# Attention interleaved with its maxima: the place of each step read from a table, and value products carried across batches

**Trace summary.** How to read it: one execution, slowest core, us unless ns; L and a number is a source line. 1 busy time by engine, 2 the same in 40 slices (tenths; PEclk the granted TensorE clock), 3 DMA queues, 4 the chain that set the end, 5 groups by cost and what they waited for, 6 DMA issues and landing times.

```text
span 763.0 us, 15337 instructions
## 1 busy us (share of the span) xinstructions
PE 676.8 (89%) x5199; PEld 341.9 (45%) x5199; DVE 542.5 (71%) x1248; ACT 500.7 (66%) x1182; POOL 257.0 (34%) x340
## 2 busy tenths in 40 slices
PE   3668899999999998999999989999998989898793
PEld 2244334333333433444334434343443325888793
DVE  6969766887866787777667878778877802797553
ACT  1422577766768876667877676867576788666572
POOL 2006609200201843513129334120261300456643
PEclk9956899999999999999999999999999999999997
DMA  8377542333321250614304324326131463532510
GB/s 223 138 241 258 201 138 70 127 108 105 119 64 64 71 180 10 202 34 162 119 18 132 120 86 128 115 102 168 38 103 44 169 206 107 164 100 77 157 35 11
DMA packets 56213, 89.88 MB, mean 118 GB/s; under 512 B 11025, under 2 KB 26925, under 8 KB 55880
## 3 DMA queue, kind: packets, MB, share of 16 engines
q1 hardware_dynamic: 50484, 79.01, 33.2%
q0 software_dynamic: 3392, 7.90, 2.9%
q10 hardware_dynamic: 2260, 2.00, 0.9%
HBM read 50.07 MB, written 36.86 MB: 114 GB/s over the span
## 4 chain that ended last, share of the span: by engine, by line
PE 53%; DVE 17%; ACT 11%; DMA 6%; issue 6%; SPq 3%; ACTq 1%; POOL 1%; DVEq 0%; POOLq 0%
PE PS L1259 15%; PE PS L1219 12%; PE PS L1285 11%; ACT arenaA L1041 7%; DVE PS L1704 5%; PE PS L1347 3%; DVE block_max L1711 3%; PE PS L1336 3%; ACT arenaB L958 2%; PE PS L1289 2%; SPq L395 2%; DVE arenaB L1382 2%; PE PS L1224 1%; DMA arenaB<-r_den 1%; DVE arenaA L1382 1%
## 5 line engine op out<-in xcount | busy, mean ns | idle before, releaser
L1041 ACT ACTIVATE arenaA<-PS 128x512 f32<-128x512 f32 (+3 forms) x768 | 332.3, 497 | 142.8 <-PE PS L1289 97.1
L1704 DVE CUSTOM_DVE_ANT_0 PS<-PS,mask 128x1024 f32<-128x1024 f32 (+3 forms) x256 | 261.4, 1035 | 87.9 <-PE PS L1219 84.8
L1285 PE MATMUL PS<-arenaA 99*128 99x512 bf16 (+3 forms) x768 | 221.3, 332 | 14.6 <-ACT arenaA L1041 11.6
L1219 PE MATMUL PS<-arenaA 96*128 96x512 bf16 (+3 forms) x768 | 200.1, 337 | 19.8 <-DVE block_max L1711 7.9
L1285 PEld LDWEIGHTS PS<-arenaA 99*128 99x128 bf16 x768 | 71.5, 97 | 202.1 <-ACT arenaA L1041 143.1
L1259 PE MATMUL PS<-arenaA,Vs 128*9 128x512 f32 (+3 forms) x1536 | 158.3, 488 | 0.0
L1711 DVE TENSOR_REDUCE block_max<-PS 128x8 f32<-128x1024 f32 (+1 forms) x96 | 100.3, 1045 | 29.6 <-PE PS L1224 27.8
L1219 PEld LDWEIGHTS PS<-arenaA 96*128 96x128 bf16 x768 | 66.9, 100 | 84.8 <-DVE maxima L1704 28.2
L1289 PE MATMUL PS<-after,identb 128*128 128x128 bf16 x512 | 104.3, 221 | 0.0
L857 POOL DMA_INDIRECT out_dram<-arenaA x46 | 46.8, 1018 | 79.6 <-DVE arenaA L1382 76.7
L1090 ACT ACTIVATE arenaA<-PS,b1p 128x128 f32<-128x128 f32 x184 | 53.0, 375 | 26.1 <-PE PS L1336 26.0
(11 more groups left out here) (220 smaller groups left out, 686.9 us busy)
## 6 DMA issues: line engine op xcount, KB each, us to landing
arenaA<-k_parts SPq DMA_DIRECT2D x96, 128.0 KB, 2.7
arenaA<-q_parts SPq DMA_DIRECT2D x93, 128.0 KB, 2.6
o_raw<-OT SPq DMA_DIRECT2D x32, 256.0 KB, 2.0
arenaA<-by_expert SPq DMA_DIRECT2D x31, 192.5 KB, 3.1
q_parts<-arenaB SPq DMA_DIRECT2D x18, 256.0 KB, 3.4
k_parts<-arenaB SPq DMA_DIRECT2D x18, 256.0 KB, 4.3
arenaA<-in_L_ffn_W_dram SPq DMA_DIRECT2D x2, 2048.0 KB, 10.7
w_turned<-arenaA SPq DMA_DIRECT2D x2, 2048.0 KB, 6.9
```

Source lines behind the costliest of these rows:

```text
L1041: a.activation(PT[:, u % EB, h, off:HALF], PS[:, 4 + n % SB_, off:HALF], ACT.Exp).then_inc(exp_ok, 1)
L1219: last = mm(PS[:, place + c0 // HALF, at:at + c1 - c0], SQ(g, h)[0:KROWS, t * P:(t + 1) * P], SK(g, h)[0:KROWS, c0:c1], start=(at == 0), s ...
L1285: last = mm(bank[:, off:HALF], SK(g, h)[0:MROWS, kb * P:(kb + 1) * P], SQ(g, h)[0:MROWS, qc * HALF + off:(qc + 1) * HALF], start=True, sto ...
L1704: v.tensor_tensor_reduce(out=src, in0=src, in1=mask[:, S - n:S], scale=1.0, scalar=-3e38, op0=ALU.add, op1=ALU.max, accum_out=maxima[:, pl ...
```

**Timings so far.**

| | before |
|---|---|
| time, median of 3 runs | 765.58 us (764.19 to 767.05) |
| span of the profiled execution | 763.0 us |
| TensorE busy (matmul) | 676.8 us, 89% |
| VectorE busy | 542.5 us, 71% |
| ScalarE busy | 500.7 us, 66% |
| GpSimd busy | 257.0 us, 34% |
| chain that ended last, by engine | TensorE 53%, VectorE 17%, ScalarE 11%, DMA 6% |

**Reference program.**

```python
h = _layernorm(x) * (1 + ca) + sa
scores = jnp.einsum('bhid,bhjd->bhij', Q, K) / scale
QJ = jnp.einsum('bhid,hde->bhie', jnp.tanh(Q), J_attn)
scores = scores + lambda_attn * jnp.einsum('bhie,bhje->bhij', QJ, jnp.tanh(K))
scores = jnp.where(causal, -jnp.inf, scores)
out = jnp.einsum('bhij,bhjd->bhid', jax.nn.softmax(scores, axis=-1), V)
x = x + ga * (out.transpose(0, 2, 1, 3).reshape(B, S, D) @ Wo.T + bo)
h = _layernorm(x) * (1 + cb) + sb
expert = jnp.argmax(feats @ centroids.T, axis=1)      # feats: h as rows
alpha = sigmoid(sum(feats * centroids[expert]))
x = x + gb * (alpha * sublayer[expert](feats) + (1 - alpha) * feats)
```

**Modification.** The places of all steps but VectorE's own are read from a table, one tuple for each group of each body; the order of the steps stays, and a step of VectorE alone takes the place of the step ahead of it. The costs and the pace go. ScalarE's sigmoid gets a fixed unit. The list of units whose value products are outstanding is made once and not once per batch, so the last two units' products of a batch are issued behind units of the next batch; the copy of their sums moves likewise to the second unit of the next batch.

```diff
-        LEAD = -1400
...
-        BEST_IN = dict(middle=2, last=1)
-
-        def schedule(prep, post, last):
+        SIGMOID_IN = dict(middle=(2, 9), last=(1, 9))
+
+        PLACES = dict(
+            first=(
+                (1, 1, 5, 5, 7, 10, 16, 16, 18, 18, 19, 21, 21, 23, 23, 25, 25, 27, 28, 28, 31, 31, 32, 33, 36, 36, 39, 39, 39, 41, 41, 44, 46),
+                (0, 1, 4, 4, 8, 10, 12, 13, 16, 18, 20, 23, 24, 26, 29, 30, 33, 34, 35, 36, 40, 41, 46),
+                (2, 2, 4, 6, 8, 10, 12, 14, 17, 21, 25, 26, 28, 29, 32, 33, 36, 38, 39, 40, 42, 45, 45),
+                (1, 1, 5, 6, 8, 11, 14, 14, 17, 21, 24, 26, 28, 31, 32, 32, 36, 38, 39, 40, 41, 44, 44)),
+            middle=(
+                (1, 4, 5, 8, 9, 14, 16, 16, 18, 19, 20, 21, 24, 24, 24, 26, 26, 27, 28, 28, 31, 32, 34, 35, 36, 36, 39, 39, 39, 41, 42, 44, 46),
+                (0, 5, 8, 9, 12, 12, 16, 16, 19, 23, 24, 26, 27, 28, 29, 31, 32, 35, 37, 38, 39, 41, 42, 45, 46),
+                (1, 3, 3, 4, 6, 6, 8, 10, 12, 13, 17, 18, 21, 21, 24, 25, 25, 27, 29, 29, 34, 35, 36, 42, 44, 46),
+                (0, 1, 3, 4, 4, 7, 9, 10, 12, 18, 20, 22, 25, 26, 28, 29, 33, 36, 37, 39, 40, 41, 46, 46)),
+            last=(
+                (2, 10, 10, 14, 16, 19, 23, 26, 27, 28, 29, 29, 31, 32, 32, 35, 36, 38, 39, 39, 40, 42, 47, 47, 47),
+                (0, 5, 8, 10, 12, 12, 16, 17, 20, 21, 24, 26, 26, 27, 28, 31, 32, 32, 34, 36, 37, 39, 42, 43, 44, 46),
+                (0, 1, 3, 4, 5, 7, 7, 10, 12, 17, 20, 22, 24, 26, 29, 30, 33, 37),
+                ()))
+
+        def schedule(body, prep, post, last):
...
-                cost = [item_cost(g, m, kind, k, prep) for m, (kind, _, k) in enumerate(seq)]
-                early = 0.82 if last and g == NG - 2 else 1.0
-                pace = early * (sum(SLOT_COST) + sum(c[1] for c in cost)) / max(1, sum(c[0] for c in cost))
-                slots, clock, m = [], 0, 0
-                for i in range(NU * HG):
-                    clock += SLOT_COST[i]
-                    while m < len(seq) and (sum(c[0] for c in cost[:m]) * pace <= clock + LEAD or i == NU * HG - 1):
-                        clock += cost[m][1]
-                        slots.append(i)
-                        m += 1
+                places, slots = list(PLACES[body][g]), []
+                for kind, _, k in seq:
+                    slots.append(places.pop(0) if kind != "D" else slots[-1] if slots else 0)
+                assert not places and slots == sorted(slots)
...
-                        if u == LAG - 1 and g:
-                            evacuate(b, g - 1, 1)
+                        if u == LAG - 1 and b * NG + g:
+                            before = b * NG + g - 1
+                            evacuate(before // NG, before % NG, 1)
                 if body == "last":
                     begin_tiles()
-                evacuate(b, NG - 1, 1)
+                    evacuate(b, NG - 1, 1)
...
+            trail = []
+
             def attention(b, body):
-                trail = []
...
-                        trail.append((g, u))
+                        trail.append((b, g, u))
                         if len(trail) > LAG:
-                            products(b, *trail.pop(0))
-                for g, u in trail:
-                    products(b, g, u)
+                            products(*trail.pop(0))
...
+            for unit in trail:
+                products(*unit)
```

More of the change, by code:

```diff
@@ L225, in build @@
                 [("m", 1, 0), ("m", 1, 1), ("T", 0, 0)] + [("m", 1, k) for k in range(2, EARLY)]
-        SLOT_COST = [70 * (kb >= 4 * qc) + (HALF - max(0, kb - 4 * qc) * P) * 0.87 for qc, kb in UNITS for h in range(HG)]
         POST = ("O0", "O1", "H0", "H1", "S", "C")
-        LEAD = -1400
         NEWTON = 3
@@ L289, in schedule @@
             return groups, n
-        BODIES = dict(first=schedule(True, STATS_AT, False), middle=schedule(True, POST_AT, False), last=schedule(False, POST_LAST, True))
+        BODIES = dict(first=schedule("first", True, STATS_AT, False), middle=schedule("middle", True, POST_AT, False), last=schedule("last", False, POST_LAST, True))
         N0 = len(FIRST)
@@ L983, in act_steps @@
                 if body != "first":
-                    g = BEST_IN[body]
-                    steps.setdefault((g, min(NU - 1, unit_of(body, g, "D", ("best", 0)))), []).append((3, sigmoid, -1))
+                    steps.setdefault(SIGMOID_IN[body], []).append((3, sigmoid, -1))
                     for name, which in (("x", (norm_x0, norm_x1)), ("h", (norm_h0, norm_h1))):
```

**Outcome.** The kernel now needs 2.7% less time.

The changed kernel takes 745.71 us (median of 4 runs, 744.87 to 746.55) against 766.32 us for the kernel before in the same runs: a ratio of 0.9726, 95% interval 0.9692 to 0.9761. That is 20.6 us less.

What follows compares the result with a forecast made beforehand. The prediction took the order in which TensorE meets its waits to set the pace, with no engine full. It summed 765.6 - 3.5 - 5 = 757 us, with 8 chances in 10 between 745 and 767.

Steps and rivals of the forecast that it cites:

- The carried products win 3.5 us at three borders: At each of three batch borders, value products carried behind later score tiles win 1 to 1.5 us, about 3.5 us.
- The hole of 3.15 us: ScalarE's gap at a batch border, 363.03 to 366.18; value products ahead of the first score tile take 1.48 us.
- slower case: Bunched earlier places meet unfreed VectorE banks, 40 us of waits grow a quarter, denominators lag: about 772 us; slower: 0.12.
- What sets the pace is the order in which TensorE meets its waits: Maxima chunks waiting in TensorE for VectorE's bank hold up score tiles and exponentials; 7.1 and 2.9 us in batch 1.
- no engine is full: In two middle-batch groups of 36 us, VectorE works 29.43 and 27.13 us, ScalarE 24.46 and 25.48.
- An eighth of the waits for VectorE, 5 us: New places remove an eighth of some 40 us of waits for VectorE over four batches, 5 us; the weakest term.

**Why the prediction was right about the direction and wrong about the size.**

The prediction said 757 us, 9 us less, as the sum of two terms: 3.5 us at the borders between batches by carrying the value products over, and 5 us from an eighth fewer waits of TensorE for VectorE by the new places. The kernel became 20.6 us faster.

**The main cause.** Attention runs in groups of four heads of a batch; a place is one of the 48 score tiles of a group, behind which TensorE is given another step. Most of these steps are chunks, the scores of the next group that VectorE reduces to maxima; TensorE then turns the maxima (the transpose), and four chunks are left behind that. The gain comes from the new places, and mainly from those of the steps ahead of the transpose. With the table alone, without carried products, the kernel took 743.87 us, as little as the changed one. With the new places up to the transpose, the old ones behind it and the products carried it took 750.77 us, against 768.03 us with all old places and the products carried. What falls is the time in which TensorE has no matmul under way in attention: 32.2 us before, 16.0 after, 21.3 with only the places ahead of the transpose new, 34.9 with the carry alone, 36.2 with only the last four chunks of each group moved. What ended the longer stops of its matmuls in attention, first before and then after the change (total us, times, longest; L1285 and L1284 are score tiles, L1219 and L1217 chunks):

```profile
PE PS L1285 <- ACT arenaA L1041: 11.6, 27, 1.1
PE PS L1219 <- DVE block_max L1711: 6.0, 11, 0.8
PE PS L1219 <- DVE maxima L1704: 4.3, 14, 0.5
```

```profile
PE PS L1284 <- ACT arenaA L1038: 4.1, 12, 0.6
...
PE PS L1217 <- DVE maxima L1703: 2.5, 9, 0.5
PE PS L1217 <- DVE mrow L1381: 2.1, 2, 2.0
PE PS L1217 <- DVE block_max L1710: 0.8, 1, 0.8
```

With the smaller rows, the stops for ScalarE fell from 14.8 to 4.3 us and those for VectorE from 13.1 to 8.7: 14.9 of the 16.2 us of stall, 10.5 of them ScalarE's. And it is TensorE's time that counts: about 46 us of matmuls added to the kernel before cost 21.5 us of attention, 28.5 us of ScalarE's time 6.2 us, 22.9 us of VectorE's time 2.1 us.

How a place takes a stall away can be read in the third group of batch 1. TensorE's timeline before, the score tiles ahead of which it stood still in the first 8 us of the group, and a chunk between two of them:

```profile
299.95 0.34 PE L1285 MATMUL PS<-arenaA 99*128 99x384 bf16 x1 [0.73 <-ACT arenaA L1041]
300.12 0.22 PE L1289 MATMUL PS<-after,identb 128*128 128x128 bf16 x1
300.18 0.49 PE L1219 MATMUL PS<-arenaA 96*128 96x512 bf16 x2
...
303.48 0.28 PE L1285 MATMUL PS<-arenaA 99*128 99x256 bf16 x1 [0.55 <-ACT arenaA L1041]
...
304.24 0.28 PE L1285 MATMUL PS<-arenaA 99*128 99x256 bf16 x1 [0.42 <-ACT arenaA L1041]
```

ScalarE at that time, in the same kernel:

```profile
297.78 1.64 ACT L958 ACTIVATE arenaB<-X,ln 128x128 f32<-128x128 f32 x4
299.32 2.21 ACT L1041 ACTIVATE arenaA<-PS 128x512 f32<-128x512 f32 x5
301.38 1.66 ACT L958 ACTIVATE arenaB<-X,ln 128x128 f32<-128x128 f32 x4
```

ScalarE norms rows here, for 1.64 and 1.66 us, and the exponentials that would free a bank of scores wait behind that. The score tile at 299.95 stands 0.73 us for them, and the chunk behind it, at 300.18, which needs nothing from ScalarE, starts only after it; VectorE's last reduction ahead of it had ended at 298.67, so its bank was free. The Trainium skill, page "PSUM — Partial Sum Buffer", section "Engine vs sequencer instructions", states that matmuls start and complete in program order; this trace agrees, since no chunk overtakes a waiting score tile. Behind the first chunk, the table puts this group's next ones at places 3, 3, 4, 6, 6, 8, 10 where they stood at 4, 5, 7, 9, 12, 16, 18. In the changed kernel the longest stop in the first 8 us of this group is one at a chunk:

```profile
292.48 0.50 PE L1217 MATMUL PS<-arenaA 96*128 96x512 bf16 x2 [0.23 <-DVE maxima L1703]
```

ScalarE norms for as long as before, but TensorE does chunks meanwhile that it would have had to do later, and the group's later part is the shorter for it: 36.1 us became 33.0. With the new places in only three groups of this kind (and the products carried) each of these groups won what it won with new places ahead of the transpose everywhere, 0.8 to 2.6 us, and the kernel took 761.68 us against 768.03 with the carry alone. TensorE's stops for ScalarE in attention fell from 16.3 to 10.1 us by it, those for VectorE only from 15.0 to 14.0.

**"The carried products win 3.5 us at three borders": wrong, they win nothing.** The hole of 3.15 us was real, and 0.79 us of each went. But the sums are copied out later, and the last batch's first group became 4.2 us longer, where VectorE waits for the denominators' transfers. With the carry alone the kernel took 768.03 us against 766.09, and with all the change but the carry 743.87 against 745.71. The prediction named this delay, but only for its slower case.

**"What sets the pace is the order in which TensorE meets its waits": right.** The claim that no engine is full was right for VectorE and ScalarE, whose added work mostly vanished in their waits. For TensorE it was right only in part, as about half of the added matmuls' time showed up.

**"An eighth of the waits for VectorE, 5 us": the step that failed.** It took one kind of wait, that of a chunk's weight load for a bank that VectorE holds, for the whole price of the order. Those waits did fall by about an eighth, from 34.1 to 29.9 us over attention (10.0 to 8.4 in batch 1); that this guess came out was luck, as the prediction could not see which waits would go. But they do not price the change: the larger part lay in score tiles that stood for ScalarE, with ready chunks behind them, which the prediction put at nothing. TensorE's matmuls stood 10.5 us less for ScalarE and 4.4 us less for VectorE. Measured with the table alone, the term was 22 us by the medians (21 by the ratio) instead of 5.

**Two readings that would have misled.** First, ScalarE's gaps at the starts of groups fell by 19.3 us, nearly the gain. With only the last four chunks of each group moved they fell by as much, and the kernel took 768.73 us: the wait came back in places 32 to 47. Second, the new places are mostly earlier, so it might be enough to be early. With the old places ahead of the transpose each two earlier in the first three batches the kernel took 773.47 us, and TensorE's stall in attention grew to 39.2 us. Its matmuls stood 20.9 us for VectorE, against 15.0 with the carry alone: this is the path that the prediction had named for a slower end, steps that meet banks which VectorE has not freed. The table moves most steps earlier too, but not all by the same.

What stays open: which rule the other groups' places follow. The runs show that it is the pattern, and one mechanism in groups where ScalarE norms; five executions of such groups hold 8.4 of the 19.9 us that the places ahead of the transpose win in attention. The runs do not take the first groups of the batches, with their projections, apart. In the last batch's first group, whose chunks the table moves up to eight places later, nothing was won: 33.4 us before, 35.3 after.

**What to carry to other kernels.**

Where several streams share one in-order engine, price an order of work by that engine's own standing time, over all releasers, and not by one kind of wait or by the holes of another engine: a hole that closes in one place may open in the next. Put independent work ahead of the instruction that is going to wait, where another engine is known to be away, rather than everything earlier. A few added instructions on each engine in turn tell quickly whose time counts.

**What the runs showed of the hardware that was not expected.**

A stream of 192 copies of 128 columns on ScalarE, 301 ns each at the median, raised its busy time in attention by only 28.5 us, and some 236 memsets of 165 ns on VectorE (of 256 in all) raised its by 22.9 us. The records of neighbours on an engine overlap: in the kernel before two exponentials start at 296.81 us and last 1.08 us together, and the norm behind them starts at 297.78; in the kernel with the memsets one of them starts at 302.75 us and lasts 0.17, and the reduction behind it starts at 302.83. So a sum of single durations overstates what an added instruction takes.
